# Expert stages with 24 result tiles and 24 row-number buffers in place of 16 of each, one core

### What is the reference?

```python
x = x + 0.5 * _L0_ffn_ref(_layernorm(x), ...)
x = x + _L0_attn_ref(_layernorm(x), ...)
x = x + 0.5 * _L0_ffn_ref(_layernorm(x), ...)
```

```python
logits = normed @ router_w.T
probs = softmax(logits)
top_v, top_i = jax.lax.top_k(probs, 2)
gates = softmax(top_v)
comb = sum(one_hot(top_i, 8) * gates[..., None], axis=1)
for e in range(8):
    out = out + comb[:, e, None] * _swiglu(normed, gate_up_w[e], down_w[e])
out = out + _swiglu(normed, shared_gate_up_w, shared_down_w)
```

### What does the change do?

Both rings get 24 entries. The eight new result tiles lie in the n0 buffers 2 and 3. The waits for stores now look back 24 tiles in place of 16. Before the copy of tile 16, the first into the new memory, VectorE waits for the third count of `s_sc[2]` and `s_sc[3]`: blocks 10 and 11 have been sent. As VectorE's steps come in groups of YR, its written-out steps are now 0 to 23 and 48 to 72, and its loop goes once over a body of 24 steps. The wait for the table of the remaining tiles, at L736 on VectorE, now stands behind step 23 in place of step 15. GpSimd's loop is the same but for the buffer it reads. A constant that nothing used, FAR, is gone.

```diff
@@ -210,7 +210,7 @@
     first = not add_attention
     xtag, tag = tag + "x", tag + "d"
     NS = TR // P
-    XR8, YR, FAR = 8, 16, 4
+    XR8, YR = 8, 24
     WCH = E * 2 * FF // NB
     NR = 8
     with ExitStack() as c:
@@ -254,7 +254,7 @@
         Xs = [late[:, 2 * TR + q * NS * DX:2 * TR + (q + 1) * NS * DX].rearrange("p (g d) -> p g d", g=NS) for q in range(XR8)]
         xsg, xh = ([act6[:, (2 * k + q) * FC * TR:(2 * k + q + 1) * FC * TR].rearrange("p (c n) -> p c n", c=FC)
                     for q in range(2)] for k in range(2))
-        homes = Os + [flat(n0[k][q][:]) for q in range(2) for k in range(TOPK)]
+        homes = Os + [flat(n0[k][q][:]) for q in range(4) for k in range(TOPK)]
         Ys = [home[:, x * TR:(x + 1) * TR].rearrange("p (g d) -> p g d", g=NS) for home in homes for x in range(2)]
         bank = [ps(c, f"{tag}_bank{q}", [P, L]) for q in range(8)]
         psT, psL, psR, psG, psU = bank[0:2], bank[2], bank[3], bank[4], bank[5]
@@ -628,14 +628,16 @@
                 copy(Th[q][:], Wh[:, bass.ds(e * (2 * FF), 2 * FF)].bitcast(F32)).then_inc(s_hl, 1)
                 wait(dve, (s_hl, 3 * s.n(off) + 1))
                 tt(Xl[q][:], Xf[q], Xh[q][:].bitcast(F32), ALU.subtract).then_inc(s_hl, 1)
-                wait(dve, (s_ld[s.slot(off)], 16 * (s.lap(off) + 1)), (s_st[s.slot(off)], 16 * NS * s.lap(off - 12)))
+                wait(dve, (s_ld[s.slot(off)], 16 * (s.lap(off) + 1)), (s_st[s.slot(off)], 16 * NS * s.lap(off + 4 - YR)))
                 copy(to[t][:], Xs[s.slot(off, XR8)][:, :, D].bitcast(U32)).then_inc(s_to, 1)
 
             def tile(s):
                 if s.on(-2, ET):
-                    wait(dve, (x_dn, s.n(-1)), (s_st[s.slot(-2)], 16 * NS * s.lap(-14)))
+                    wait(dve, (x_dn, s.n(-1)), (s_st[s.slot(-2)], 16 * NS * s.lap(2 - YR)))
                     if isinstance(s.i, int) and s.n(-2) == 8:
                         wait(dve, (s_sc[0], 3 * SC), (s_sc[1], 3 * SC), (s_nb, NB), (s_tp, NB))
+                    if isinstance(s.i, int) and s.n(-2) == 16:
+                        wait(dve, (s_sc[2], 3 * SC), (s_sc[3], 3 * SC))
                     copy(Ys[s.slot(-2, YR)], xY).then_inc(s_y, 1)
                 if s.on(1, ET):
                     split(s, 1)
```

### Where does the old version spend its time?

The page is one execution under the profiler, slowest core; times in us unless marked ns, Lnnn a source line. Parts: engine busy times, 40 slices in busy tenths (PEclk is TensorE's granted clock), DMA queues, the critical chain, the costliest instruction groups (busy, mean ns, idle before and its releaser), DMA issues. The chain is left out here.

```text
span 2218.8 us, 64909 instructions
## 1 busy us (share of the span) xinstructions
PE 2034.5 (92%) x22952; PEld 1239.0 (56%) x22953; DVE 1922.7 (87%) x4202; ACT 1265.3 (57%) x2997; POOL 1262.3 (57%) x1873
## 2 busy tenths in 40 slices
PE   7897999777999999999999999999999777989990
PEld 4587999633444444444444444444444565989990
DVE  6984666586999999999999999999999688866666
ACT  3454555345666666666666666666666245545550
POOL 3777765322555555555555555555555367777550
PEclk8998999889999999999999999999999889999995
DMA  5342222277011021101201110121000234422217
GB/s 161 89 133 72 87 80 69 80 228 193 3 40 31 12 40 40 27 15 40 40 19 23 40 40 12 30 59 40 7 2 7 68 94 126 104 80 87 69 50 231
DMA packets 163712, 147.89 MB, mean 67 GB/s; under 512 B 51858, under 2 KB 138002, under 8 KB 162898
## 3 DMA queue, kind: packets, MB, share of 16 engines
q1 hardware_dynamic: 144288, 108.31, 19.6%
q0 software_dynamic: 17280, 35.56, 4.7%
q10 hardware_dynamic: 1874, 0.51, 0.1%
HBM read 87.81 MB, written 60.45 MB: 67 GB/s over the span
## 5 line engine op out<-in xcount | busy, mean ns | idle before, releaser
L1327 PE MATMUL ps_scores<-c_relw,stat_rel 64*64 64x512 f32 x4096 | 938.7, 597 | 0.0
L1394 ACT ACTIVATE probs<-ps_scores,neg_max 128x512 f32<-128x512 f32 x1024 | 695.8, 684 | 397.4 <-DVE neg_max L1369 396.1
L1369 DVE TENSOR_REDUCE neg_max<-ps_scores 128x1 f32<-128x512 f32 x1024 | 645.8, 664 | 10.5 <-PE ps_scores L1327 9.6
L1362 DVE STREAM_TRANSPOSE probs_T<-probs 128x1024 f32<-128x1024 f32 x512 | 627.5, 1226 | 0.0
L1315 PE MATMUL ps_scores<-keys,stat_keys 64*64 64x512 f32 x2560 | 588.2, 595 | 0.5 <-ACT probs L1394 0.5
L1327 PEld LDWEIGHTS ps_scores<-c_relw,stat_rel 64*64 64x64 f32 x4096 | 279.1, 133 | 278.1 <-issue 210.7
L1315 PE MATMUL ps_scores<-c_batch,stat_keys 64*64 64x512 f32 x1536 | 354.1, 597 | 5.0 <-POOL stat_rel L1262 3.0
L1260 POOL TENSOR_TENSOR stat_keys<-queries_by_head,c_mask 128x128 f32<-128x128 f32 x320 | 152.4, 476 | 312.1 <-PE ps_scores L1327 312.1
L1287 PEld LDWEIGHTS ps_values<-probs_T,values_diag 128*32 128x32 f32 x8192 | 208.2, 109 | 205.3 <-issue 204.0
L1287 PE MATMUL ps_values<-probs_T,values_diag 128*32 128x128 f32 x8192 | 276.1, 276 | 1.1 <-DVE probs_T L1362 1.1
L1315 PEld LDWEIGHTS ps_scores<-keys,stat_keys 64*64 64x64 f32 x2560 | 171.5, 132 | 122.7 <-issue 112.6
(11 more groups left out here) (297 smaller groups left out, 3718.6 us busy)
## 6 DMA issues: line engine op xcount, KB each, us to landing
c_batch<-dispatched SPq DMA_DIRECT2D x142, 129.0 KB, 2.2
qkv_record<-f1c_rec SPq DMA_DIRECT2D x16, 768.0 KB, 3.9
f1c_Y<-expert_out SPq DMA_DIRECT2D x32, 256.0 KB, 4.3
f2c_Y<-expert_out SPq DMA_DIRECT2D x32, 256.0 KB, 4.6
c_batch<-qkv_record SPq DMA_DIRECT2D x24, 256.0 KB
keys<-qkv_record SPq DMA_DIRECT2D x20, 256.0 KB
attn_out_T<-attn_out SPq DMA_DIRECT2D x16, 256.0 KB, 2.0
c_Os<-attn_out_T SPq DMA_DIRECT2D x16, 256.0 KB, 3.2
```

Of the source, the lines that this page charges most:

```text
L1327: m = nc.tensor.matmul(out, SR[n // 2 % NS][p, h, :, :].rearrange("p h a -> p (h a)"), R[p, w0:w0 + L], start=False, stop=True)
L1362: nc.vector.transpose(PT[G % 2][:, :, 2 * pair:2 * pair + 2, :, :].rearrange("p r i h a -> p r (i h a)"), Pr[U % NPAIR][:].rearrange("p i ...
L1369: nc.vector.reduce_max(nmx[U % NPAIR][:, n % 2:n % 2 + 1], psS[U % NPAIR][:, n % 2, :], AX, negate=True).then_inc(s_mx, 1)
L1394: nc.scalar.activation(Pr[s][:, n % 2, :], psS[s][:, n % 2, :], ACT.Exp, bias=nmx[s][:, n % 2:n % 2 + 1], accum_out=rs[:, G % 2, tt:tt + 1 ...
```

### How long did it take before?

| | |
|---|---|
| Median of 3 runs | 2221.39 us (2219.1 to 2222.46) |
| Profiled execution | 2220.59 us |
| Its span | 2218.8 us |
| Mean granted TensorE clock | 0.959 |
| First expert stage, from the first result copy to the last | 143.29 to 417.04 us |
| Second expert stage, the same | 1894.24 to 2162.18 us |

### What was predicted before the run?

The kernel was taken as close to TensorE's rate, except where experts wait for GpSimd's late stores. Gains of 17.0 + 7.6 + 3.4 = 28.0 us take the median from 2221.4 to 2193.4 us; range 2188 to 2201.

### What happened to the run time?

Change in run time: -1.2%.

| | before | changed |
|---|---|---|
| Median | 2220.33 us (4 runs, 2219.1 to 2222.46) | 2193.52 us (4 runs, 2189.5 to 2195.58) |
| Ratio | | 0.9883, 95% interval 0.9871 to 0.9896 |
| Profiled execution, span | 2220.59, 2218.8 | 2192.66, 2190.5 |
| First expert stage, first to last result copy | 273.75 us | 256.69 us |
| Second expert stage, the same | 267.94 us | 256.96 us |

The two stages are 17.06 and 10.98 us shorter, 28.04 together, and the span is 28.3 us shorter. All the gain is between the first and the last result copy of the two stages. The medians are 26.8 us apart, and their ratio puts the gain at 26.0 us of 2220, between 23 and 29. The kernel before was run once more beside the changed one, so its median here is that of 4 runs.

The account below looks back on a forecast made before the run.

Parts of the forecast that it names:

- The hole in the first stage: First expert stage, VectorE's wait at L632 for tile 0's store and the slow clock behind it: 17.0 us gained.
- The second stage: Second expert stage: 7.6 us gained from the wait for tile 0's store, plus 3.4 us from VectorE's loop jumps.
- The 3.4 for the jumps: VectorE's two loop jumps back in the second stage, 1.7 us lost at each: 3.4 us gained.
- What is late next: Row numbers of tile 24, first stage: due at 221.8, tile 0 stored at 208.9, 13 us of slack; no new wait.
- The loads from tile 24 on: SyncE issues them once the dispatch has landed, at 205.3; tile 24 is wanted at 223.2: cost nothing.
- GpSimd's pitch: GpSimd's stores: 1.27 us per issue, 2.54 per tile, below the beat of 3.705, catching up at tile 54.
- The rival with GpSimd as the bound: Expert stages: over 1.51 us per issue GpSimd ends later than before; at 1.6, 2245 us; chance 2%.
- The added wait: VectorE before the copy of result tile 16, for the dispatch of blocks 10 and 11: zero cost.
- Straight code stalls: VectorE's longer written-out program pays eight fetches, 13.6 us, without the 3.4 gain: 2210 us; chance 6%.
- A new stall in the combine loops: Fetch gain fails or moved code stalls in the combine loops: 2197, up to 2200 us; chance 14%.
- Tile 24 as the new wall: Stores or loads come late because the dispatch slows beside running experts; half the gain goes, about 2207 us; chance 4%.
- The change does nothing: The wait at L632 is not for the buffers: 2221 us; chance 2%.

Follow-up runs that it names:

- the first experiment: 24 row-number buffers with 16 result tiles, VectorE's 73 steps written out, against the kernel before: 2200.97 us, ratio 0.9928.
- the pause experiments: Powers on GpSimd before its first store: four in the changed kernel 2194.55 us, eight 2200.67 us; four in the kernel before 2238.47 us.
- the straight kernels: VectorE's 73 steps written out without a loop; against the kernel before, ring 16: 2215.62 and 2218.42 us; 16 row-number buffers with 24 result tiles: 2214.27 us.
- that with its four powers: The kernel before with four powers on GpSimd between the end of the dispatch and its first store: 2238.47 us, ratio 1.0103.
- the three ratios: Against the kernel before, VectorE's steps written out: both rings 16, 0.9994 and again 0.9991; 16 row-number buffers with 24 result tiles, 0.9983.
- the ring of 16, straight, twice: Both rings 16 as in the kernel before, VectorE's 73 steps written out: 2215.62 us, ratio 0.9994; repeated with more rounds, 2218.42 us, ratio 0.9991.

### Why was the prediction right?

**The number.** The median was forecast as 2193.4 and is 2193.52. That it is this near is luck: the kernel before came out 1.1 us lower than the 2221.4 that the sum started from, and the gain 1.2 us smaller than 28.0. The mechanism holds term by term, as follows.

**The hole in the first stage.** Forecast 17.0 us, measured 17.06 between first and last copy. It took in the slow clock because it was read as three steps against three beats, and not as a wait; where I later reckoned with the wait alone (the first experiment) I was 1.8 us short.

**The second stage.** Forecast 7.6 + 3.4, measured 10.98 in the trace. That the 7.6 are the wait for tile 0's store is borne out by the pause experiments. The 3.4 for the jumps are right for the trace, as the straight kernels show by the same 3.4 us less behind tile 29: the pauses are in the profiles of both kernels with two jumps (the one before, and that with its four powers) and in none of the other twelve profiles. As a term of the median they are not shown at this size; 2.4 us is the average of the three ratios. It would fit the median's gain of 26.0 to 26.8 against the trace's 28, but whether each execution has the pauses is not known, as only one of each kernel was profiled.

**What is late next.** The forecast that row numbers of tile 24 have 13 us of slack was tested from both sides: a pause of 11.8 us was free, one of 23.1 made a wait of 8.3 us at that very tile. The prediction did not see that GpSimd's own pace has about the same slack: at 1.31 us each, the last of 142 issues that start at 203.98 could be at about 389, 14 us ahead of where it is, 402.89. The loads from tile 24 on cost nothing, as said; SyncE's longest wait for the end of the dispatch is 10.6 us and was 10.3, and TensorE's rows show no wait for loaded rows.

**GpSimd's pitch.** Here a term was mis-sized, without weight for the sum. I counted 84 issues from 205.29 to 310.57; by the names there were 82 (tile 40 is the first in n0 memory, and 310.57 is its second issue), so the pitch is 105.28 / 81 = 1.30 us and not 1.27. In the changed kernel it is (349.01 - 203.98) / 111 = 1.31. GpSimd caught up at tile 56 at 351, not at tile 54 at about 340. The rival with GpSimd as the bound needed 1.51 and is so a little nearer than I wrote, but still far. The Trainium skill's lock between VectorE's copies and GpSimd's descriptors (SBUF — State Buffer, "SBUF: two separate sides" and the section behind it) gives no 3.1 us here: most issues took 0.96 us with 0.30 between them, and the longest of the first stage 1.35.

**The added wait** cost nothing: no wait at L641 other than for TensorE's last tile.

**The rivals.** Straight code stalls: excluded by the ring of 16, straight, twice. A new stall in the combine loops: none in the trace. Tile 24 as the new wall: only with 23 us of pause. The change does nothing: refuted by the result and by the pause in the kernel before.

### What carries over to other kernels?

A ring between a fast and a late engine is sized by the lateness at the start: entries times the beat must cover the time from the first tile's entry to its release. In the kernel before that was 73.4 us for the row numbers, from 135.45 to 208.89. Undisturbed, tile 20 comes 71.2 to 71.7 us after tile 0, so 20 entries are 0 to 3 us short from one execution to the next, and 24 leave some 13 us; more than that brings nothing here. Ask then how late the slow engine may start by its own pace, since no ring helps beyond that: here about 14 us, little more than the 24 entries allow. Look for every buffer that is handed over in the same step, since the smallest ring counts: 64 bytes per partition of row numbers held back 16 of the 26 us. Read a hole as steps against beats, so that the slow clock behind it is counted.

### What was not expected?

The jump back of a VectorE loop of 16 tiles left pauses of 2.4 to 2.8 us in the second stage in two kernels, at both jumps, and none in the first stage, which has the same loop. VectorE made up for part of each: in the kernel before, the three steps around a jump took 12.9 and 12.8 us in place of 11.1. What decides it was not tried. The Trainium skill's two cache lines of 256 instructions (Advanced Engine Details and Errata, "ISA Cache") would allow for such a thing, and no run here shows it to be the cause.

The first stage starts anywhere from 142.1 to 147.3 us in the fourteen profiled executions, with no kernel early or late for a reason that the runs show. At 16 entries a late start is absorbed by the hole, for GpSimd's dispatch sets its end: the kernel with the latest start had 14.5 us of wait in place of 16.7. At 24 a late start should go into the total; this is argued from the stage's fixed length of 256.7 to 257.0 us and not shown apart.
